# Bringing an expert's up weights in by one DMA per visit in place of a VectorE copy

## The chip, the cores and the metric

The kernel runs on one core of a Trainium2 chip. The metric is the device time of one execution in microseconds, the median of several runs. Engines are named as in the profile: PE is TensorE (PEld its weight loads), DVE is VectorE, ACT is ScalarE, POOL is GpSimd, SP is SyncE, which here only issues DMAs and waits.

## What is computed

64 tiles of 128 rows with 128 features go through an attention layer and then through a layer of 8 experts with 2 of 8 chosen for each row. The change lies in the second layer; in the reference it is

```python
logits = xf @ gate_w + gate_b
probs = softmax(logits)
top2_vals, top2_idx = top_k(probs, 2)
cw = zeros((N, 8)).at[arange(N)[:, None], top2_idx].add(top2_vals)
...
h = gelu(xf @ w1[e] + b1[e])
y = h @ w2[e] + b2[e]
acc = acc + cw[:, e][:, None] * y
```

with the last three lines run for every expert e. N is 8192; w1[e] is 128 x 256, w2[e] is 256 x 128, all in float32. Most rows of cw's columns are zero, so the kernel computes only the products that are needed.

## The kernel before, in words

The first part of the kernel (some 255 us) is the attention layer with the routing. It writes each row to DRAM, sorted by its pair of experts (28 pairs), and ends with a list of 155 visits that VectorE packs into `table` in SBUF (line 1151, semaphore `table_made`). A visit is one tile of 128 sorted rows with one expert; sorted as they are, 64 tiles need 155 visits at most. The list is known only at run time, so every engine reads it into registers, a block of 8 visits at a time (class `Listed`, `values_load` at line 274), and computes addresses from it.

The second part works through the visits, with each engine's order written out by hand:

- POOL gathers the rows of a tile from DRAM (line 432), 36 tiles ahead and then one gather after each `place`. `place` (line 441) writes a finished tile to the output once the visits that touch it are combined.
- VectorE normalises a gathered tile into XN (`prepare`, line 1169), TensorE transposes it (`turn_rows`, line 747) and ScalarE copies it to SBUF (line 568).
- The weights of all 8 experts lie in SBUF in `experts`, loaded at the start of the program by SP: w1 in columns 0 to 255, the first bias b1 in the next 2, then w2, then the second bias b2 in three bfloat16 rows. For visit u VectorE copies the first 258 columns of its expert into `WS[u % 4]` (`stage`, line 1159), as the fixed address that TensorE and ScalarE then read.
- TensorE's `up` (line 756) multiplies the two halves of w1 with the tile; it waits for the transposed tile, for `staged` and for gelu of visit u - 3. ScalarE applies gelu with b1 as its bias (line 559). `down` (lines 767 and 768) multiplies with w2, straight from `experts`, and adds b2 as one more matmul; it waits for gelu and for `combined` of visit u - 4.
- VectorE's `combine` (line 1177) scales the result by the row's weight and adds it to the tile.

VectorE's order in a visit u is: combine(u), stage(u + 4), after an even u prepare(u // 2 + 4), and after the visits 0, 4, 9, 16, 24, 32 and 40 find_rows (lines 1122 to 1126, four instructions), which works out the row numbers for eight further gathers. TensorE's order is up(u + 2), down(u), and after an odd u turn_rows((u - 1) // 2 + 3). SP has nothing to do in this part but to wait for the last output.

Of the kernel before, what the change touches and what calls it, by code (L numbers as in the profile page):

```python
# [24 lines left out]


def bass_gat_moe_kernel(nc, x, xT, adj, w_rows, w_cols, att_cols, gate_w, gate_b, w1, b1, w2, b2,
                        plan, out):
    f32, bf16 = mybir.dt.float32, mybir.dt.bfloat16
    u32, i32, u8 = mybir.dt.uint32, mybir.dt.int32, mybir.dt.uint8  # L30
# [2 lines left out]
    P = 128  # L33
# [4 lines left out]
    E = 8  # L38
    F = 256
    FC = F // P  # L40
# [3 lines left out]
    UNITS = 2 * G + PAIRS - 1  # L44
    UPS, RING = 3, 4
# [11 lines left out]

    CW, NIL, ID, RS, MEAN, VAR, ROW = P, P + E, P + E + 1, P + E + 2, P + E + 3, P + E + 4, P + 2 * E

    B1C, W2C, B2C, EXP = F, F + FC, F + FC + FC * P, F + FC + FC * P + P // 2  # L60
    STAGED = F + FC
    HALF = E // 2
    C_MEM, C_EXPERT = 0, HALF * PAIRS
    C_TILE, C_LOW, C_HIGH = C_EXPERT + HALF, C_EXPERT + HALF + 1, C_EXPERT + HALF + 2
# [22 lines left out]
    with ctx:  # L87
        def sb(name, shape, dt=f32):
            return ctx.enter_context(nc.sbuf_tensor(name, shape, dt))

        def sem(name):
            return ctx.enter_context(nc.semaphore(name))

        def sems(name, n):
            return [sem(f"{name}{i}") for i in range(n)]
# [17 lines left out]
        experts = sb("experts", [P, E, EXP])  # L113
# [25 lines left out]
        p = [sb(f"p{i}", [P, T, P]) for i in range(2)]  # L139
# [37 lines left out]
        table = sb("table", [1, NU // 2], i32)  # L177
        XR = sb("XR", [P, G, ROW])
        XN = [sb(f"XN{i}", [P, P]) for i in range(XNS)]
        WS = [sb(f"WS{i}", [P, STAGED]) for i in range(RING)]  # L180
        gT = [sb(f"gT{i}", [P, FC, P]) for i in range(RING)]
        warm = sb("warm", [P, 1])

# [4 lines left out]
        up_ps, down_ps, xT_ps = bank[0:3], bank[3:7], bank[7]  # L188
# [7 lines left out]
        b2_made, b2_placed = sem("b2_made"), sem("b2_placed")  # L196
        b2_in, expert_in, b2_chain = sem("b2_in"), sem("expert_in"), sem("b2_chain")
# [19 lines left out]
        where_made, sums_made, base_done, listed_made, list_done, table_made = map(  # L217
            sem, ("where_made", "sums_made", "base_done", "listed_made", "list_done", "table_made"))
        row_in = sems("row_in", ROWS_IN)
        xn_m, xT_done, xT_m, staged = sem("xn_m"), sem("xT_done"), sem("xT_m"), sem("staged")  # L220
        up_done, gelu_made, down_done, combined = sem("up_done"), sem("gelu_made"), sem("down_done"), sem("combined")
        y_out = sems("y_out", OUTS)

# [40 lines left out]
        class Listed:  # L264
# [24 lines left out]
            def address(self, *aps):  # L289

                for ap in aps:
                    self.eng.lower_ap(ap)

        def flat(ap):
            return ap.rearrange("p a n -> p (a n)")


        @block.sync
        def _(sp):

            def load(q):

                i, at = q % LOADS, slice(q * T, (q + 1) * T)
                if q >= LOADS:
                    sp.wait_ge(x_in[i], 16 * (q // LOADS))
                    sp.wait_ge(xT_in[i], 16 * (q // LOADS))
                    sp.wait_ge(adj_in[i], 16 * (q // LOADS))
                    sp.wait_ge(h_done, 2 * (q - LOADS + 1))
                sp.dma_start(x_all[:, at, :], x[:, at, :]).then_inc(x_in[i], 16)
                sp.dma_start(xT_in_[i][:], xT[:, at, :]).then_inc(xT_in[i], 16)  # L310
                sp.dma_start(adj_all[:, at, :], adj[:, at, :]).then_inc(adj_in[i], 16)

            for q in range(2):
                load(q)
            sp.dma_start(gw[:], gate_w).then_inc(gate_in, 16)
            sp.dma_start(gbias[:], gate_b.partition_broadcast(P)).then_inc(gate_in, 16)
            sp.dma_start(consts[:], plan).then_inc(plan_in, 16)
            for q in range(2, LOADS):
                load(q)
            sp.dma_start(b2_raw[:, 0, :], b2.rearrange("(r w) -> r w", r=B2P)).then_inc(b2_in, 16)  # L320

            sp.dma_start(experts[:, :, 0:F], w1).then_inc(expert_in, 16)
            sp.dma_start(experts[:, :, W2C:B2C], w2).then_inc(expert_in, 16)
            sp.dma_start(experts[:, :, B1C:W2C], b1).then_inc(expert_in, 16)
            for q in range(LOADS, GROUPS):
                load(q)

            sp.wait_ge(b2_made, 1)
            sp.wait_ge(pool_const, N_CONST)
            for i in range(3):  # L330
                for e in range(E):
                    per = B2P // E
                    sp.dma_start(experts[i:i + 1, e, B2C:EXP].bitcast(bf16), b2_parts[e * per:(e + 1) * per, i, :]).then_inc(b2_placed, 16)


            for i in range(OUTS):
                sp.wait_ge(y_out[i], 16 * (G // OUTS))
# [119 lines left out]
        def _(act):  # L457
# [95 lines left out]
            def gelu(u):  # L553

                act.wait_ge(up_done, u + 1)
                if u >= RING:
                    act.wait_ge(down_done, u - RING + 1)
                for i in range(FC):
                    last = act.activation(gT[u % RING][:, i, :], up_ps[u % UPS][:, i * P:(i + 1) * P], ACT.Gelu,  # L559
                                          bias=WS[u % RING][:, B1C + i:B1C + i + 1])  # L560
                last.then_inc(gelu_made, 1)

            def take_xT(t):
# [7 lines left out]
            for u in range(UNITS):  # L571
                gelu(u)
                if u < AHEAD_XT - 1:
                    take_xT(u + 1)
                elif u % 2 == 1:
                    take_xT((u - 3) // 2 + AHEAD_XT)
# [3 lines left out]
        def _(pe):  # L580
            mm, tr = nc.tensor.matmul, nc.tensor.transpose
# [152 lines left out]
            for i in range(HALF):  # L734
                mm(seven[0:1, 0:NU], codes[:, i:i + 1], listed[:, i, :], start=(i == 0), stop=False)
                last = mm(seven[0:1, 0:NU], codes[:, HALF:HALF + 1], listed[:, i, :], start=False, stop=(i == HALF - 1))
# [12 lines left out]
            def up(u, tile):  # L749

                pe.wait_ge(xT_m, min(u // 2 + 1, G))
                pe.wait_ge(staged, u + 1)
                if u >= UPS:
                    pe.wait_ge(gelu_made, u - UPS + 1)
                for i in range(FC):
                    last = mm(up_ps[u % UPS][:, i * P:(i + 1) * P], WS[u % RING][:, i * P:(i + 1) * P], tile,  # L756
                              start=True, stop=True)
                last.then_inc(up_done, 1)

# [8 lines left out]
                mm(ps, ones[:], b2_rows, start=False, stop=True).then_inc(down_done, 1)  # L768

            visits = Listed(pe, mybir.EngineType.PE)  # L770
            tile_at = lambda u: flat(XT[:, bass.ds(visits.tile(u), 1), :])

            def expert_at(u):

                whole = experts[:, bass.ds(visits.expert(u), 1), :]
                return [flat(whole[:, :, W2C + i * P:W2C + (i + 1) * P]) for i in range(FC)], flat(whole[:, :, B2C:EXP]).bitcast(bf16)

            pe.wait_ge(table_made, 1)
            turn_rows(0)
            for u in range(AHEAD_UP):  # L780
                tile = tile_at(u)
                visits.address(tile)
                up(u, tile)
            for t in range(1, AHEAD_XT):
                turn_rows(t)
            for u in range(UNITS):
                parts, b2_rows = expert_at(u)
                visits.address(*parts, b2_rows)
                if u + AHEAD_UP < UNITS:
                    tile = tile_at(u + AHEAD_UP)  # L790
# [9 lines left out]
        def _(dve):  # L800
# [100 lines left out]
            for hd in range(H):  # L901
                part = slice(hd * HD, (hd + 1) * HD)
                last = dve.tensor_copy(att[part, :].rearrange("p (s h) -> p s h", s=2)[:, :, hd], att_raw[part, :])
# [246 lines left out]
            pack.end()  # L1150
            tt(table[:], packed[:], two[:, :, 1], ALU.add).then_inc(table_made, 1)  # L1151
            dve.wait_ge(table_made, 1)
            dve.wait_ge(expert_in, 16 * 3)
            dve.wait_ge(b2_placed, 16 * 3 * E)

            def stage(u, expert):


                dve.tensor_copy(WS[u % RING][:], expert).then_inc(staged, 1)  # L1159

            def prepare(t):

# [9 lines left out]
            def combine(u, total, weight):  # L1172

                dve.wait_ge(down_done, u + 1)
                if u >= 1:
                    dve.wait_ge(combined, u)
                stt(total, down_ps[u % RING][:, 0:P], weight, total, ALU.mult, ALU.add).then_inc(combined, 1)  # L1177

            visits = Listed(dve, mybir.EngineType.DVE)
            expert_at = lambda u: flat(experts[:, bass.ds(visits.expert(u), 1), 0:STAGED])  # L1180

            def row_of(u):

                row = flat(XR[:, bass.ds(visits.tile(u), 1), :])
                return row[:, 0:P], row[:, CW:ROW][:, bass.ds(visits.column(u), 1)]

            for u in range(RING):
                stage(u, expert_at(u))
            for t in range(AHEAD_XN):
                prepare(t)  # L1190
            for u in range(UNITS):
                total, weight = row_of(u)
                visits.address(total, weight)
                if u + RING < UNITS:
                    expert = expert_at(u + RING)
                    visits.address(expert)
                combine(u, total, weight)
                if u + RING < UNITS:
                    stage(u + RING, expert)
                if u % 2 == 0:  # L1200
                    prepare(u // 2 + AHEAD_XN)
                if u in FIND:
                    find_rows(FIND.index(u) + 1)
# [57 lines left out]
```

## Time and profile before

| | us |
|---|---|
| median of 3 runs | 449.42 |
| lowest and highest run | 449.41, 450.23 |
| the profiled execution, own time | 449.57 |
| its span, first to last instruction | 447.8 |
| PE busy in it | 379.0 |
| DVE busy | 331.9 |
| ACT busy | 295.6 |
| POOL busy | 256.3 |

The profile is of one execution. Times in it count from the span's start; the execution's own time holds 1.8 us more, which lie around the span. A row of instructions gives how often they ran, their busy time and mean duration, and the idle time of the engine just before them with what ended it. "Issue" there means that the engine waited for nothing that the profile shows. The mean granted TensorE clock was 0.953 of full speed.

### The profile page before, as it was taken

How to read it: one execution, taken by the hardware profiler on the slowest of the kernel's cores; microseconds unless marked ns; L12 is line 12 of the kernel's file. 1: busy time of each engine (PE TensorE's matmuls, PEld its weight loads, DVE VectorE, ACT ScalarE, POOL GpSimd, SP SyncE). 2: the span in 40 equal slices, each digit the busy share in tenths (PEclk: the TensorE clock that was granted, in tenths of full speed). 3: DMA queues.
4: the chain of work that ended last, by engine and by line, in shares of the span. 5: the costliest groups of instructions: out<-in, count | busy, mean ns of one | idle time of the engine just before them, and what ended most of it. 6: DMA issues, size and time to landing. Idle time of an engine off the chain costs nothing.

```text
span 447.8 us, 12967 instructions
## 1 busy us (share of the span) xinstructions
PE 379.0 (85%) x3163; PEld 332.5 (74%) x3191; DVE 331.9 (74%) x1774; ACT 295.6 (66%) x874; POOL 256.3 (57%) x311
## 2 busy tenths in 40 slices
PE   6689888889888888988765588788899999999994
PEld 3458777778777676877663268788799999999993
DVE  4365999999999999989867737676666666665552
ACT  1379888888888889888821035565667766776552
POOL 3211335665665566555566567776777777643543
PEclk9558999999999999999988869999999999999999
DMA  7811112222112200000001112221121121101110
GB/s 238 255 61 54 42 54 76 80 70 79 50 51 75 81 28 16 28 27 30 24 31 34 40 53 62 62 62 46 58 59 55 55 59 56 51 31 33 33 36 25
DMA packets 17351, 26.43 MB, mean 59 GB/s; under 512 B 5632, under 2 KB 10112, under 8 KB 17280
## 3 DMA queue, kind: packets, MB, share of 16 engines
q0 software_dynamic: 6144, 13.64, 9.9%
q1 hardware_dynamic: 10704, 11.82, 8.4%
q8 instruction: 30, 0.49, 0.5%
q14 instruction: 41, 0.34, 0.2%
q10 hardware_dynamic: 432, 0.13, 0.1%
HBM read 16.67 MB, written 8.91 MB: 57 GB/s over the span
## 4 chain that ended last, share of the span: by engine, by line
DVE 36%; PE 33%; issue 16%; POOL 7%; ACT 4%; DMA 2%; SPq 1%; POOLq 0%; DVEq 0%; ACTq 0%
PE bank L756 11%; PE bank L767 9%; DVE z L858 8%; POOL out L441 7%; DVE bn L824 4%; PE bank L661 2%; PE bank L646 2%; DVE cols L873 2%; ACT gT L559 2%; DVE outn L934 1%; PE bank L768 1%; PE bank L628 1%; PE bank L616 1%; PE bank L747 1%; DVE rden L929 1%
## 5 line engine op out<-in xcount | busy, mean ns | idle before, releaser
L559 ACT ACTIVATE gT<-bank,WS 128x128 f32<-128x128 f32 x310 | 96.8, 363 | 66.3 <-PE bank L756 66.1
L756 PE MATMUL bank<-x_all,WS 128*128 x620 | 102.8, 289 | 11.9 <-issue 6.1
L1177 DVE SCALAR_TENSOR_TENSOR XR<-bank,XR 128x128 f32 x155 | 54.4, 351 | 63.7 <-PE bank L768 57.4
L756 PEld LDWEIGHTS bank<-x_all,WS 128*128 128x128 f32 x620 | 82.7, 194 | 18.4 <-issue 13.2
L767 PE MATMUL bank<-experts,gT 128*128 x620 | 95.8, 278 | 0.0
L441 POOL DMA_INDIRECT out<-XR x64 | 63.0, 984 | 42.2 <-DVE XR L1177 33.6
L767 PEld LDWEIGHTS bank<-experts,gT 128*128 128x128 f32 x620 | 83.0, 195 | 0.0
L486 ACT ACTIVATE p<-z,nmax 128x128 f32<-128x128 f32 x256 | 81.6, 403 | 1.0 <-PE bank L628 1.0
L383 POOL DMA_INDIRECT rows_by_pair<-R,slot_i x64 | 65.3, 1020 | 16.7 <-issue 14.2
L432 POOL DMA_INDIRECT XR<-rows_by_pair,row_at x64 | 61.6, 962 | 22.7 <-issue 15.5
L646 PE MATMUL bank<-h,pT 128*128 128x132 f32 (+2 forms) x512 | 69.6, 280 | 0.0
L858 DVE CUSTOM_DVE_ANT_0 z<-bank,w 128x128 f32<-128x128 f32 x256 | 58.6, 284 | 10.0 <-ACT w L475 9.8
L646 PEld LDWEIGHTS bank<-h,pT 128*128 128x128 f32 x512 | 64.2, 194 | 0.8
L1159 DVE COPY WS<-experts 128x258 f32 x155 | 49.4, 320 | 1.0 <-DVE table L1151 1.0
L376 POOL TENSOR_TENSOR R<-outn,x_all 128x512 f32<-128x512 f32 x16 | 20.4, 1273 | 38.4 <-DVE outn L934 38.4
L628 PE MATMUL bank<-ident,p 128*128 128x128 f32 x256 | 41.0, 285 | 0.0
L459 ACT ACTIVATE pT<-bank 128x512 f32<-128x512 f32 x64 | 37.9, 592 | 4.7 <-PE bank L646 4.7
L508 ACT ACTIVATE h<-bank,rs 128x160 f32<-128x160 f32 x64 | 21.7, 391 | 27.9 <-PE bank L661 27.8
L475 ACT ACTIVATE w<-bank 128x512 f32<-128x512 f32 x64 | 38.2, 597 | 0.0
L768 PE MATMUL bank<-experts,ones 128*128 x155 | 34.5, 222 | 0.0
L616 PE MATMUL bank<-rows 6*128 6x128 bf16 x256 | 26.5, 226 | 9.0 <-DVE rows L1039 5.5
L628 PEld LDWEIGHTS bank<-ident,p 128*128 128x128 f32 x256 | 31.2, 146 | 0.6 <-issue 0.2
(139 smaller groups left out, 574.5 us busy)
## 6 DMA issues: line engine op xcount, KB each, us to landing
x_all<-in_x SPq DMA_DIRECT2D x16, 256.0 KB, 2.7
xT<-in_xT SPq DMA_DIRECT2D x16, 256.0 KB, 3.2
experts<-in_w SPq DMA_DIRECT2D x2, 1024.0 KB, 8.6
adj_all<-in_adj SPq DMA_DIRECT2D x16, 64.0 KB, 2.9
rows_by_pair<-R,slot_i POOLq DMA_INDIRECT x64, 2.3
XR<-rows_by_pair,row_at POOLq DMA_INDIRECT x64, 2.5
out<-XR POOLq DMA_INDIRECT x64, 2.3
experts<-b_parts SPq DMA_DIRECT2D x24, 0.2 KB
```

The costliest lines, as they stand in the source:

```text
L383: pool.indirect_dma_start(rows_dram, bass.IndirectOffsetOnAxis(ap=slot_i[q % 2][:, t:t + 1], axis=0), R[q % RN][:, t, :].bitcast(i32), Non ...
L432: pool.indirect_dma_start(XR[:, t, :].bitcast(i32), None, rows_dram, bass.IndirectOffsetOnAxis(ap=row_at[:, t:t + 1], axis=0)).then_inc(ro ...
L441: pool.indirect_dma_start(out, bass.IndirectOffsetOnAxis(ap=XR[:, t, ID:ID + 1].bitcast(u32), axis=0), XR[:, t, 0:P], None).then_inc(y_out ...
L486: last = act.activation(p[u % 2][:, t, :], z[u % ZN][:, t, :], ACT.Exp, scale=-1.0, bias=nmax[u % ZN][:, t:t + 1])
L559: last = act.activation(gT[u % RING][:, i, :], up_ps[u % UPS][:, i * P:(i + 1) * P], ACT.Gelu, bias=WS[u % RING][:, B1C + i:B1C + i + 1])
L628: last = tr(pT_ps[u % 2][:, t * P:(t + 1) * P], p[u % 2][:, t, :], ident[:])
L646: last = mm(pv_ps[t // 2][:, at:at + wide], pT[u % 2][:, t, :], values[:, first:first + wide], start=True, stop=True)
L756: last = mm(up_ps[u % UPS][:, i * P:(i + 1) * P], WS[u % RING][:, i * P:(i + 1) * P], tile, start=True, stop=True)
L767: mm(ps, gT[u % RING][:, i, :], parts[i], start=(i == 0), stop=False)
L858: last = dve.tensor_tensor_reduce(z[u % ZN][:, t, :], e_ps[u % 2][:, t * P:(t + 1) * P], w[u % 2][:, t, :], -1.0, FAR, ALU.add, ALU.min, n ...
L1159: dve.tensor_copy(WS[u % RING][:], expert).then_inc(staged, 1)
L1177: stt(total, down_ps[u % RING][:, 0:P], weight, total, ALU.mult, ALU.add).then_inc(combined, 1)
```

## The change

The up weights and the first bias no longer go into `experts`. The host puts both into one array w1 of 8 x 128 x 258, and SP, once the list of visits is there, issues one DMA for each visit: from the expert's block in DRAM, whose address it computes from the list, into `WS[u % 8]`. The ring has eight buffers in place of four, each with a semaphore of its own. From visit 8 on SP waits before the DMA for gelu of visit u - 8, the last reader of the buffer. VectorE's `stage` and the address work for it are gone, `up` waits for the DMA's semaphore, and the waits for w2 and b2, which VectorE held for all, move to TensorE ahead of the visits. w2 is still loaded at the start, and b2 stays in its matmul.

```diff
-    B1C, W2C, B2C, EXP = F, F + FC, F + FC + FC * P, F + FC + FC * P + P // 2
-    STAGED = F + FC
+    B1C, STAGED, STAGES = F, F + FC, 8
+    B2C, EXP = FC * P, FC * P + P // 2
...
-        WS = [sb(f"WS{i}", [P, STAGED]) for i in range(RING)]
+        WS = [sb(f"WS{i}", [P, STAGED]) for i in range(STAGES)]
...
+        def flat1(ap):
+            return ap.rearrange("a p n -> (a p) n")
...
-            sp.dma_start(experts[:, :, 0:F], w1).then_inc(expert_in, 16)
-            sp.dma_start(experts[:, :, W2C:B2C], w2).then_inc(expert_in, 16)
-            sp.dma_start(experts[:, :, B1C:W2C], b1).then_inc(expert_in, 16)
+            sp.dma_start(experts[:, :, 0:B2C], w2).then_inc(expert_in, 16)
...
+            visits = Listed(sp, mybir.EngineType.SP)
+            sp.wait_ge(table_made, 1)
+            for u in range(UNITS):
+                if u >= STAGES:
+                    sp.wait_ge(gelu_made, u - STAGES + 1)
+                sp.dma_start(WS[u % STAGES][:], flat1(w1[bass.ds(visits.expert(u), 1), :, :])).then_inc(staged[u % STAGES], 16)
...
-                                          bias=WS[u % RING][:, B1C + i:B1C + i + 1])
+                                          bias=WS[u % STAGES][:, B1C + i:B1C + i + 1])
...
-                pe.wait_ge(staged, u + 1)
+                pe.wait_ge(staged[u % STAGES], 16 * (u // STAGES + 1))
...
-                    last = mm(up_ps[u % UPS][:, i * P:(i + 1) * P], WS[u % RING][:, i * P:(i + 1) * P], tile,
+                    last = mm(up_ps[u % UPS][:, i * P:(i + 1) * P], WS[u % STAGES][:, i * P:(i + 1) * P], tile,
...
+            pe.wait_ge(expert_in, 16)
+            pe.wait_ge(b2_placed, 16 * 3 * E)
...
-            dve.wait_ge(expert_in, 16 * 3)
-            dve.wait_ge(b2_placed, 16 * 3 * E)
-
-            def stage(u, expert):
-
-
-                dve.tensor_copy(WS[u % RING][:], expert).then_inc(staged, 1)
...
-            for u in range(RING):
-                stage(u, expert_at(u))
...
-                if u + RING < UNITS:
-                    expert = expert_at(u + RING)
-                    visits.address(expert)
                 combine(u, total, weight)
-                if u + RING < UNITS:
-                    stage(u + RING, expert)
```

## Rows read from the trace of the kernel before

**Rows 1.** Busy time by stretch of the visits; columns in the first line.

```profile
core 0: us, PE busy (x) PEld busy (x) DVE busy (x) ACT busy (x) POOL busy (x), PEclk, DMA share, GB/s
...
269.00:324.40 55.40, 47.19 (x410) 44.70 (x409) 38.32 (x132) 32.32 (x107) 41.37 (x43) 1.00 0.21 58
324.40:442.00 117.60, 114.70 (x1014) 110.38 (x1011) 73.71 (x253) 77.68 (x254) 73.30 (x76) 1.00 0.15 46
```

**Rows 2.** Timeline of PEld: start, us, what, idle before and releaser.

```profile
274.55 0.52 PEld L756 LDWEIGHTS bank<-x_all,WS 128*128 128x128 f32 x4 [1.03 <-issue]
...
281.28 0.52 PEld L756 LDWEIGHTS bank<-x_all,WS 128*128 128x128 f32 x4 [1.36 <-ACT x_all L568]
...
290.46 0.52 PEld L756 LDWEIGHTS bank<-x_all,WS 128*128 128x128 f32 x4 [1.51 <-issue]
...
321.10 0.52 PEld L756 LDWEIGHTS bank<-x_all,WS 128*128 128x128 f32 x4 [1.54 <-issue]
...
324.25 0.14 PEld L747 LDWEIGHTS bank<-ident,XN 128*128 128x128 f32 x1
...
350.72 0.52 PEld L756 LDWEIGHTS bank<-x_all,WS 128*128 128x128 f32 x4 [0.22 <-issue]
...
359.32 0.52 PEld L756 LDWEIGHTS bank<-x_all,WS 128*128 128x128 f32 x4 [0.24 <-issue]
...
439.30 0.53 PEld L756 LDWEIGHTS bank<-x_all,WS 128*128 128x128 f32 x4
```

**Rows 3.** Waits of PEld in the visits: us in total, times, longest.

```profile
PEld bank L756 <- issue: 13.2, 23, 1.5
```

**Rows 4.** Timeline of VectorE around the last find_rows, after visit 40.

```profile
318.48 0.42 DVE L1122 TENSOR_TENSOR passed<-consts,seg 128x224 f32<-128x224 f32 x1
...
319.77 0.17 DVE L1126 TENSOR_TENSOR row_at<-skipped,consts 128x8 uint32<-128x8 f32 x1
320.47 0.35 DVE L1177 SCALAR_TENSOR_TENSOR XR<-bank,XR 128x128 f32 x1 [0.53 <-issue]
320.74 0.28 DVE L1159 COPY WS<-experts 128x258 f32 x1
...
321.72 0.34 DVE L1169 TENSOR_SCALAR XN<-XR 128x128 f32<-128x128 f32 x1
```

**Rows 5.** Page, group of the staging copies: busy, mean ns, idle before.

```profile
L1159 DVE COPY WS<-experts 128x258 f32 x155 | 49.4, 320 | 1.0 <-DVE table L1151 1.0
```

**Rows 6.** POOL: its wait for VectorE, and the place that ends its catching up.

```profile
POOL out L441 <- DVE XR L1177: 33.6, 36, 2.5
...
389.51 1.01 POOL L441 DMA_INDIRECT out<-XR  x1 [0.69 <-DVE XR L1177]
```

**Rows 7.** The SP queue: issues of loads, and one line's issues together.

```profile
2.64 0.43 SPq L310 DMA_DIRECT2D xT<-in_xT  x1
...
14.28 2.74 SPq L309 DMA_DIRECT2D x_all<-in_x  x1
...
L333 SPq DMA_DIRECT2D experts<-b_parts x24: 572/573/735, 148.9 to 163.3; - x24
```

**Rows 8.** Start of the visits, and the loads of the visit list (min/median/max ns).

```profile
256.47 1.12 DVE L1159 COPY WS<-experts 128x258 f32 x4 [0.95 <-DVE table L1151]
258.81 0.34 DVE L1169 TENSOR_SCALAR XN<-XR 128x128 f32<-128x128 f32 x1 [1.22 <-DMA XR<-rows_by_pair,row_at]
...
260.32 0.97 PEld L756 LDWEIGHTS bank<-x_all,WS 128*128 128x128 f32 x8 [0.92 <-ACT x_all L568]
...
L274 DVEq TENSOR_LOAD <-table x20: 339/343/593, 255.6 to 435.5; - x20
```

**Rows 9.** Page: rate of the DMAs in 40 slices; landing of the x loads.

```profile
GB/s 238 255 61 54 42 54 76 80 70 79 50 51 75 81 28 16 28 27 30 24 31 34 40 53 62 62 62 46 58 59 55 55 59 56 51 31 33 33 36 25
...
x_all<-in_x SPq DMA_DIRECT2D x16, 256.0 KB, 2.7
```

**Rows 10.** Waits from 8 to 60 us, the one on a DMA.

```profile
PE bank L600 <- DMA gbias<-in_gate_b: 1.0, 1, 1.0
```

More of the change, by code:

```diff
@@ L24, with bass_gat_moe_kernel @@
 from contextlib import ExitStack
-def bass_gat_moe_kernel(nc, x, xT, adj, w_rows, w_cols, att_cols, gate_w, gate_b, w1, b1, w2, b2,
+def bass_gat_moe_kernel(nc, x, xT, adj, w_rows, w_cols, att_cols, gate_w, gate_b, w1, w2, b2,
                         plan, out):
@@ L219, in bass_gat_moe_kernel @@
         row_in = sems("row_in", ROWS_IN)
-        xn_m, xT_done, xT_m, staged = sem("xn_m"), sem("xT_done"), sem("xT_m"), sem("staged")
+        xn_m, xT_done, xT_m = sem("xn_m"), sem("xT_done"), sem("xT_m")
+        staged = sems("staged", STAGES)
         up_done, gelu_made, down_done, combined = sem("up_done"), sem("gelu_made"), sem("down_done"), sem("combined")
@@ L775, in expert_at @@
                 whole = experts[:, bass.ds(visits.expert(u), 1), :]
-                return [flat(whole[:, :, W2C + i * P:W2C + (i + 1) * P]) for i in range(FC)], flat(whole[:, :, B2C:EXP]).bitcast(bf16)
+                return [flat(whole[:, :, i * P:(i + 1) * P]) for i in range(FC)], flat(whole[:, :, B2C:EXP]).bitcast(bf16)
             pe.wait_ge(table_made, 1)
@@ L1179, in _ @@
             visits = Listed(dve, mybir.EngineType.DVE)
-            expert_at = lambda u: flat(experts[:, bass.ds(visits.expert(u), 1), 0:STAGED])
             def row_of(u):
@@ L1244 @@
         "gate_b": ready(L0_ffn_gate_b),
-        "w1": ready(np.asarray(L0_ffn_W1).transpose(1, 0, 2)),
-        "b1": ready(np.asarray(L0_ffn_b1).reshape(E, F // P, P).transpose(2, 0, 1)),
+        "w1": ready(np.concatenate([np.asarray(L0_ffn_W1), np.asarray(L0_ffn_b1).reshape(E, F // P, P).transpose(0, 2, 1)], axis=2)),
         "w2": ready(np.asarray(L0_ffn_W2).reshape(E, F // P, P, P).transpose(2, 0, 1, 3).reshape(P, E, F)),
```

## The prediction, made before the change was run

> **What bounds the kernel now.** I read the windows of the visits first, then the waits of TensorE's weight loads, then the timelines of TensorE and VectorE around one such wait, and last the rows of POOL and of the SP queue. The change touches the visits only, which run from about 255 us to the end. They have two stretches. From 324.4 to 442 us PE is busy 114.7 of 117.6 us: there TensorE sets the pace, and 8 visits take 8.60 us (350.72 to 359.32) [rows 1, 2]. From 269 to 324.4 us the granted clock is 1.00 (2.4 GHz) as in the later stretch, but PE is busy only 47.2 of 55.4 us [rows 1]; 8.2 us are lost there, and that is where the change can earn.
>
> The list of waits files 13.2 us before L756 under "issue", 23 times [rows 3], that is, under no releaser. I don't take that name over. Six of these gaps are long: 1.03 us before 274.55, 1.36 before 281.28, and four of 1.50 to 1.54, the first before 290.46 and the last before 321.10, with some 10.2 us from one to the next [rows 2]. VectorE shows what they are. After visit 40 it runs find_rows, 318.48 to 319.94; then combine of visit 41 starts only at 320.47, and the copy that stages visit 45 runs from 320.74 to 321.02 [rows 4]. TensorE's weight load for visit 45 starts at 321.10 [rows 2], 0.08 us after that copy. So `up` waits for `staged`, and `staged` waits in VectorE's line behind find_rows. The other five gaps stand in the same way behind the find_rows of visits 4, 9, 16, 24 and 32, with the copy's end 0.07 to 0.08 us ahead of the load. The remaining "issue" gaps come once in 8 visits (0.22 and 0.24 us in the steady part [rows 2]), where a new block of the visit list is loaded; the change leaves those.
>
> **The change, part by part.** *The copies go.* 155 copies, 49.4 us of VectorE [rows 5]. In the steady stretch that saves nothing: VectorE is busy 73.7 of 117.6 us there [rows 1], so PE hides it. What is gained is that `up` no longer stands behind find_rows: 1.03 + 1.36 + 4 x 1.515 = 8.45 us, all on TensorE's line, which sets the end.
>
> *What is late next?* VectorE still does find_rows, and TensorE depends on it through `combined` and through `prepare`. The nearest is the transpose: the XN of tile 25 is made from 321.72 for 0.34 us [rows 4], and its turn_rows loads at 324.25 [rows 2]. Without the gap that would be 324.25 - 1.54 = 322.71, still 0.65 us after XN is made, and VectorE itself will be 0.57 us earlier for two copies of 0.28 us fewer. So I take no part of the 8.45 us back. POOL: it waits on L1177 36 times for 33.6 us, and its run of back-to-back places, 1.27 us each, ends at 389.51, where it has caught up with VectorE [rows 6]. With VectorE 8.45 us earlier it catches up later: a tile takes two visits, 2.15 us, so 8.45 / (2.15 - 1.27) = 10 places more, at some 402 us, still 30 us before the end. Nothing lost.
>
> *The DMAs come.* Each visit brings in 128 rows of 1032 bytes, 129 KB. Three costs, of which the trace shows none directly.
> (a) Pace of the SP queue. An issue of the same 128-row form took 0.43 us; 24 small ones came 0.62 us apart (148.9 to 163.3) [rows 7]. To this comes address work: VectorE's first copy began 0.95 us after the table was there, of which the list's load took 0.59, so 0.37 us for address and dispatch; a list load is 0.34 us per 8 visits later on [rows 8], 0.04 per visit. That is 0.84 to 1.03 us per visit; I take 0.85, as the row of the same shape is the nearest, against the 1.075 us that TensorE takes. The bounds lie further apart: below, 0.43, the issue alone; above, 2.74, an issue that stood behind a full queue [rows 7].
> (b) Landing. 256 KB landed 2.7 us after issue [rows 9]. A slot of the ring of eight is free once gelu of visit u - 8 is done, which `up` of visit u - 5 needs anyway; so 5 visits, 5.4 us, are left for 0.85 + 2.7 = 3.55 us. Cost nothing; the cover is 1.8 us.
> (c) The start. The table is there at 255.5; SP needs the same 0.95 us, so the first transfer lands at 256.5 + 2.7 = 259.2 and the second at 260.0. The first `up` loads at 260.32 because the first gathered row arrives just before 258.81 and must be normalised, transposed and copied [rows 8]. So 1.1 us are in hand, and the copies of the first four visits, which end before 258.81, were not on that path: no gain. The early transfers share the DMA engines with the first gathers: at 238 to 255 GB/s, as in the first slices [rows 9], one transfer is 0.53 us. I take 0.3 us, half of one; nothing to 3 us (a whole transfer and its landing late) are the ends.
> At the same rate 155 transfers fill 0.53 of each 1.08 us, beside the 15% to 21% of now [rows 1]: room enough.
>
> *The load at the start of the program.* 1 MB and the small loads of the first bias go out of SP's queue; the load of x behind them took 2.74 us to issue [rows 7]. Gain nothing: between 8 and 60 us the one wait on a DMA is that for gate_b [rows 10], which is issued ahead of them.
>
> **Sum.** 449.57 us is the profiled execution's own time, 447.8 its span. 449.57 - 8.45 + 0.3 = 441.4; the median is 0.15 lower, so **441.3 us**.
>
> **The rivals.**
> *The SP queue becomes the bound (slower).* If SP takes p us per visit, the last `up` can't load before 256.5 + 154 p + 2.7. Now it loads at 439.30 [rows 2], by my sum at 431.2. So p decides from 1.12 on, and from 1.17 on the kernel is slower than before. At p = 1.3 (the 0.62 of the small DMAs with twice the address work taken) the last `up` is at 459.4, 20.1 us later than now: 469.5 us. For it speaks that no DMA with an address from a register stands in this trace on SP; against it, that 0.85 has 0.3 us to go.
> The Trainium skill, DMA: Bandwidth & Descriptors, section Bandwidth, gives 0.95 us for 64 KB and 6.15 us for 1 MB and advises batches of at least 1 MiB; an estimate from that page, between its two points, is 1.3 us for 129 KB if the transfers don't overlap, and by the formula above that would be 469 us. The page measured another issuing path (GpSimd's), and the rate in the trace's first slices [rows 9] speaks against it here.
> *The wait changes its name.* TensorE then stands behind find_rows through `combined` or XN in place of `staged`. For it: the margin above, 0.65 us plus 0.57, is smaller than a gap. If half of each gap comes back, 449.42 - 4.2 + 0.3 = 445.5 us; if all, 449.7.
> *The copy is not the cause.* The profile says "issue", and for 281.28 ACT; then nothing is saved: 449.4 to 449.7 us. Against it: six starts at 0.07 to 0.08 us after a copy's end.
>
> **How the numbers follow.** The forecast has 0.79. SP as bound 0.10, all slower. The renamed wait 0.06, of which 0.04 faster and 0.02 same; the copy not the cause 0.05, same. About 0.2%, 0.9 us, is what a measurement of this kernel can tell from no change. Faster 0.83, same 0.07, slower 0.10. The range goes from 440.2 (the 8.45 us, and 0.8 more if start and list gaps shrink a little) to 444.3 (the start at its upper end of 3 us), which leaves out the rivals with 0.21.
>
> **What would show it.** Right: the gaps before L756 around the six find_rows at 0.3 us or less, PE over 95% busy from 269 us on, some 8.6 us per 8 visits all through, the SP queue waiting for gelu (L559) between issues, POOL's places still waiting for L1177 at the end. Wrong: L756 waiting on the new DMA, in the steady part too, with issues on SP closer than 0.1 us to one another (SP as bound); long gaps before L767 or L747 after find_rows (renamed wait); gaps before L756 as before (other cause); or the first `up` later than 261.5 us.

## The result, and the profile after the change

The changed kernel takes 433.97 us (median of 4 runs, 431.53 to 434.21) against 449.83 us for the kernel before (4 runs, 449.41 to 450.28). The ratio is 0.9653 with a 95% interval of 0.9617 to 0.9689. The direction was forecast, the size was not: 8.1 us were predicted and about 15.9 came, outside the range of 440.2 to 444.3.

The profiled execution took 433.75 us, with a span of 432.0. First the busy times by stretch, from the windows view; columns as in [rows 1]. The first row of each block is visits 8 to 48, the second visits 48 to 154. The changed kernel:

```profile
272.00:314.00 42.00, 42.00 (x383) 41.16 (x381) 26.71 (x84) 30.50 (x101) 31.63 (x35) 1.00 0.70 187
314.00:423.50 109.50, 109.50 (x992) 107.96 (x992) 47.26 (x143) 76.51 (x251) 78.51 (x82) 1.00 0.64 176
```

The kernel before, over the same visits:

```profile
272.50:324.70 52.20, 44.13 (x381) 41.72 (x381) 35.52 (x123) 30.27 (x101) 38.91 (x40) 1.00 0.20 57
324.70:439.30 114.60, 112.17 (x992) 108.26 (x993) 72.33 (x249) 76.38 (x250) 71.49 (x74) 1.00 0.16 46
```

PE is now busy without a gap in both stretches. The 8.1 us in which PE stood idle in visits 8 to 48 are gone, as forecast; but that stretch is 10.1 us shorter, and visits 48 to 154 also went from 114.60 to 109.50 us, which was not forecast. The DMA share rose from 0.16 and 0.20 to 0.64 and 0.70.

The waits of PEld from 256.5 us on answer to [rows 3]:

```profile
PEld bank L597 <- issue: 1.9, 7, 0.3
PEld bank L765 <- ACT x_all L577: 1.5, 2, 0.8
```

`up` is now line 765. Its 13.2 us under "issue" are gone altogether, not only the long gaps. The timeline of PEld in the steady part answers to the last rows of [rows 2]; between the first and the second of these rows lie 8 visits, and again between the second and the third:

```profile
355.77 0.52 PEld L765 LDWEIGHTS bank<-x_all,WS 128*128 128x128 f32 x4
...
364.14 0.52 PEld L765 LDWEIGHTS bank<-x_all,WS 128*128 128x128 f32 x4
...
372.57 0.52 PEld L765 LDWEIGHTS bank<-x_all,WS 128*128 128x128 f32 x4
```

8 visits take 8.37 and 8.43 us where they took 8.60. Four transposes of some 0.09 us each are in that; once they end (the last is at 393.37 us), 8 visits take 8.02 us.

The SP queue and the start, from the view of line 343 and of line 275 (durations min/median/max in ns) and from timelines; they answer to [rows 7, 8]:

```profile
L343 SPq DMA_DIRECT2D WS<-in_w x155: 332/333/1286, 257.4 to 417.2; - x155
...
L275 SPq TENSOR_LOAD <-table x20: 295/300/521, 256.5 to 414.9; - x20
...
256.27 0.22 DVE L1162 TENSOR_TENSOR table<-packed,bank 1x80 int32<-1x80 f32 x1
257.43 4.67 SPq L343 DMA_DIRECT2D WS<-in_w  x8
...
261.41 0.98 PEld L765 LDWEIGHTS bank<-x_all,WS 128*128 128x128 f32 x8 [0.84 <-ACT x_all L577]
```

SP begins 0.94 us after the table, and issues eight transfers without a pause, 0.62 us from start to start with their address work; the ninth, at 263.43 us, is the first that has to wait for a gelu. The first `up` is 4.92 us after the table, against 4.81 before.

### The profile page after: what moved, and what is told of

Its sections match the earlier page's. It is cut to its first block, busy times and chain, and to the rows that moved or that the text cites. A ratio compares the mean times of both kernels' runs of the same rounds, so it can differ in the third digit from the quotient of the medians.

```text
span 432.0 us, 13228 instructions
## 1 busy us (share of the span) xinstructions
PE 382.1 (88%) x3191; PEld 332.1 (77%) x3191; DVE 295.7 (68%) x1619; ACT 295.2 (68%) x874; POOL 255.1 (59%) x311
## 3 DMA queue, kind: packets, MB, share of 16 engines
q0 software_dynamic: 6144, 13.64, 10.5%
## 4 chain that ended last, share of the span: by engine, by line
PE 44%; DVE 36%; issue 10%; POOL 5%; DMA 2%; ACT 1%; SPq 1%; POOLq 0%; DVEq 0%
PE bank L765 14%; PE bank L776 13%; DVE z L869 8%; DVE bn L835 4%; POOL out L450 4%; PE bank L655 3%; PE bank L670 2%; DVE cols L884 2%; PE bank L756 2%; PE bank L637 2%; PE bank L777 2%; DVE outn L945 1%; DVE top L984 1%; PE bank L622 1%; PE bank L625 1%
## 5 line engine op out<-in xcount | busy, mean ns | idle before, releaser
L1181 DVE SCALAR_TENSOR_TENSOR XR<-bank,XR 128x128 f32 x155 | 54.4, 351 | 81.8 <-PE bank L777 77.3
L765 PE MATMUL bank<-x_all,WS 128*128 x620 | 101.4, 287 | 1.1 <-ACT x_all L577 1.1
L450 POOL DMA_INDIRECT out<-XR x64 | 62.2, 972 | 26.5 <-DVE XR L1181 14.9
L869 DVE CUSTOM_DVE_ANT_0 z<-bank,w 128x128 f32<-128x128 f32 x256 | 58.6, 284 | 10.1 <-ACT w L484 9.9
L622 PE MATMUL bank<-mask,identb 128*128 128x512 bf16 x64 | 25.9, 405 | 5.3 <-issue 2.3
L670 PE MATMUL bank<-wu,xT 128*128 128x160 f32 x128 | 28.4, 349 | 1.4 <-ACT h L517 0.8
```

The source lines that it names most:

```text
L450: pool.indirect_dma_start(out, bass.IndirectOffsetOnAxis(ap=XR[:, t, ID:ID + 1].bitcast(u32), axis=0), XR[:, t, 0:P], None).then_inc(y_out ...
L765: last = mm(up_ps[u % UPS][:, i * P:(i + 1) * P], WS[u % STAGES][:, i * P:(i + 1) * P], tile, start=True, stop=True)
L869: last = dve.tensor_tensor_reduce(z[u % ZN][:, t, :], e_ps[u % 2][:, t * P:(t + 1) * P], w[u % 2][:, t, :], -1.0, FAR, ALU.add, ALU.min, n ...
```

## The experiments

Nine more kernels were run, and the changed one again. For all of them I read the same four moments from the timeline of PEld, the weight load of `up` for the first visit, for visits 8 and 48 and for the last (154). Visits 8 to 48 hold the six find_rows that cost; visits 48 to 154 hold none.

| kernel | median us | 0 to 8 | 8 to 48 | 48 to 154 | 0 to 154 |
|---|---|---|---|---|---|
| before | 449.83 | 12.21 | 52.13 | 114.64 | 178.98 |
| changed | 433.97 | 10.53 | 42.07 | 109.50 | 162.10 |
| copies, ring of eight | 439.02 | 9.47 | 48.72 | 110.29 | 168.48 |
| DMA, and unread copies | 437.67 | 10.66 | 46.75 | 109.52 | 166.93 |
| DMA, and a wait for the unread copies | 461.18 | 11.69 | 54.43 | 121.84 | 187.96 |
| before, find_rows first | 449.79 (1) | 12.35 | 43.76 | 114.46 | 170.57 |
| the same, ring of five | 444.51 (1) | 11.48 | 42.17 | 110.42 | 164.07 |
| DMA, ring of four | 457.73 (1) | 11.44 | 47.77 | 124.95 | 184.16 |
| DMA, ring of five | 439.32 (1) | 8.79 | 42.62 | 113.90 | 165.31 |
| DMA in halves | 508.99 (1) | 11.56 | 61.77 | 164.14 | 237.47 |
| b2 on VectorE | 473.87 | 10.77 | 59.39 | 128.48 | 198.64 |
| changed, again | 433.43 | 10.54 | 42.14 | 109.55 | 162.23 |

(1) one run; the others have four. Stretches are of the profiled execution, in us. The runs were made on several chips. Beside the first four experiments of this list the kernel before took 449.48 us, beside the last two 449.12, and beside the rings of five, the ring of four and the halves 446.49 in a single run; so a single time compares to within some 3 us only, and the argument rests on the stretches.

### Copies by VectorE, into a ring of eight

```diff
-        WS = [sb(f"WS{i}", [P, STAGED]) for i in range(RING)]
+        WS = [sb(f"WS{i}", [P, STAGED]) for i in range(STAGES)]
...
-                if u + RING < UNITS:
-                    stage(u + RING, expert)
+                if u + STAGES < UNITS:
+                    stage(u + STAGES, expert)
```

> The kernel before with its VectorE copies kept, but into a ring of eight buffers, copied eight visits ahead in place of four. Theory A (lead): what was lost is that the staged weights came only about 0.25 us before TensorE could use them, so that find_rows (six gaps, 8.45 us) and each load of the visit list (19 gaps of 0.2 to 0.5 us, 6.7 us) showed; who moves the bytes does not matter. Then 8 visits take 8.4 us as in the changed kernel, first to last up is 162 to 166 us in place of 179.0, and the time is 434 to 438 us. Theory B (load): what was lost is VectorE's time for 155 copies, in its line or at its port to SBUF; then first to last up stays near 179 us and the time near 449.5 us.

439.02 us, ratio to before 0.9763 (0.973 to 0.9795), and 168.48 us from first to last `up`: both a little outside what theory A allowed. No DMA, every copy still on VectorE, and 10.5 of the changed kernel's 16.9 us between first and last `up` are there. In the part after find_rows theory A holds nearly whole: 110.3 against 109.5 us. Around find_rows it does not: 48.7 against 42.1 us. The first row below is the last instruction of the find_rows after visit 32, the second the `up` of visit 40 behind it; the others are from the lists of waits of PEld and of PE in the visits.

```profile
306.88 0.18 DVE L1126 TENSOR_TENSOR row_at<-skipped,consts 128x8 uint32<-128x8 f32 x1
...
310.52 0.52 PEld L756 LDWEIGHTS bank<-x_all,WS 128*128 128x128 f32 x4 [0.69 <-ACT x_all L568]
...
PEld bank L756 <- ACT x_all L568: 6.4, 8, 1.2
...
PE bank L756 <- DVE WS L1159: 2.1, 3, 1.1
PE bank L747 <- DVE XN L1169: 1.4, 2, 0.8
```

The copies are not late: from visit 8 on each ends 2.7 us or more before the load of its `up`, so the row that names WS names the wrong releaser. What is late is XN, which VectorE makes behind find_rows. Six gaps of 0.3 to 1.2 us stand before the `up` of visits 12, 16, 24, 32, 40 and 48, and five of these are visits whose `up` has a load of the visit list ahead of it. At visit 40 XN of a later tile ends at 309.16 us; TensorE's sequencer, which stood at that tile's transpose, goes on 0.05 us later, loads the list from 309.67 and gets to the `up` at 310.52. That `up` needs neither that tile nor the copy of it by ScalarE which the row names: the list load shows because the sequencer was held up. A stretch at half clock is also in the 48.7 (granted clock 0.96 between 270.8 and 319.5 us, 3.4 us of it at 1.2 GHz). So theory B has a share around find_rows, and only there.

### The DMA, and copies that nobody reads

```diff
+            def stage(u, expert):
+
+                dve.tensor_copy(CP[u % RING][:], expert).then_inc(copied, 1)
...
                 combine(u, total, weight)
+                if u + RING < UNITS:
+                    stage(u + RING, expert)
```

> The changed kernel, with VectorE's 155 copies put back at their old places, into buffers that nothing reads; nobody waits for them. Theory A (lead): the copies hide again, 8 visits take 8.4 us, the time stays at 433 to 436 us. Theory B (load): the time goes back most of the way to 449 us, as VectorE's line and its find_rows are as long as before.

437.67 us, ratio 0.9747 (0.9689 to 0.9805): between the two theories, nearer to A but outside its 433 to 436. It parts by stretch in the same way: 109.52 us after find_rows, the changed kernel's own value, and 46.75 around them, 4.7 more. The windows view shows the two stretches:

```profile
270.60:317.30 46.70, 43.05 (x382) 41.28 (x380) 35.76 (x125) 30.88 (x102) 35.60 (x37) 1.00 0.64 175
317.30:426.80 109.50, 109.46 (x991) 107.95 (x992) 72.34 (x252) 76.17 (x249) 75.82 (x78) 1.00 0.62 173
```

In the second VectorE is busy 72.3 us, 25 more than in the changed kernel, and PE's 109.5 us don't move. VectorE's busy time as such was worth nothing there; around find_rows the copies cost 4.7 us even where nobody waits for them. XN stands behind them: before the gaps it ends 0.05 to 0.6 us ahead of its transpose, where the changed kernel has 1.0 us or more, and the six gaps before the `up` of visits 12, 16, 24, 32, 40 and 48 add up to 4.6 us.

### The DMA, and a wait for the unread copies

```diff
                 pe.wait_ge(staged[u % STAGES], 16 * (u // STAGES + 1))
+                pe.wait_ge(copied, u + 1)
```

> As the run before, but up also waits for the copy of its visit (which it doesn't read), as in the kernel before; the weights still come by DMA into the ring of eight. Theory A (lead): the wait alone brings back the six gaps at find_rows and the gaps at the list loads, first to last up is 177 to 180 us and the time 448 to 451 us. Rival C (source): TensorE gains from weights that come by DMA, as for instance list gaps that go because SBUF is read less by VectorE; then a part of the 16 us stays and the time is 440 us or less.

461.18 us, ratio 1.0268 (1.022 to 1.0316). The wait brings both kinds of gap back, with the weights still coming by DMA, and rival C falls: the six long ones stand before visits 9, 14, 21, 29, 37 and 45 as in the kernel before (1.0 to 1.6 us), and every list load shows again (0.4 to 0.7 us). But first to last `up` took 187.96 us where 177 to 180 were expected and the kernel before takes 178.98. PE's wait for the copies, and the two wait instructions of its sequencer (min/median/max ns):

```profile
PE bank L767 <- DVE CP L1172: 9.4, 8, 1.8
...
L763 PEldq EVENT_SEMAPHORE  x155: 51/51/51, 262.7 to 450.6; - x155
...
L765 PEldq EVENT_SEMAPHORE  x152: 51/51/51, 266.3 to 450.7; - x152
```

`up` has two wait instructions here where the kernel before has one. The second starts 0.105 us (median) after the first, and the load of `up` 0.025 us after the second ends. With the copy only just in time, the second wait has little to hide in: 154 times 0.105 us would be 16 us, the most that it could cost, and 9.0 came. This reading of the excess is argued, not tried by itself. (The other 2.6 us of the time are the table, which this execution made at 258.10 us.) The rows of 51 ns also say that the length of such a record is no measure of a wait: here each record begins after the wait is over.

### find_rows ahead of the visits, with the ring of four and then of five

```diff
-    FIND = (0, 4, 9, 16, 24, 32, 40)
+    FIND = ()
...
+            for i in range(1, G // CHUNK):
+                find_rows(i)
             for u in range(RING):
                 stage(u, expert_at(u))
```

> The kernel before with all eight find_rows ahead of the first visit, nothing else changed. It parts the two terms. Theory A: the six long gaps go (8.45 us) while the list gaps of 0.2 to 0.5 us stay, since staged still comes 0.25 us ahead; 8 visits take 8.6 us throughout, first to last up is about 170.5 us. Seven find_rows of about 1.8 us put off the first up by some 10 to 12.7 us, so the time is 451 to 454 us. Rival D: the list gaps are an after-effect of find_rows; then they go too, 8 visits take 8.4 us and first to last up is 164 us or less.

First to last `up` took 170.57 us, as expected to a tenth. Visits 8 to 48 lost 8.37 us (52.13 to 43.76), which is the 8.45 us of the six gaps; visits 48 to 154 stayed (114.64 and 114.46). The list gaps stand as before, every 8 visits, so rival D falls:

```profile
PEld bank L756 <- issue: 6.3, 17, 0.5
...
342.57 0.52 PEld L756 LDWEIGHTS bank<-x_all,WS 128*128 128x128 f32 x4 [0.34 <-issue]
...
351.20 0.52 PEld L756 LDWEIGHTS bank<-x_all,WS 128*128 128x128 f32 x4 [0.20 <-issue]
```

The time, 449.79 us, is lower than expected, because a find_rows took some 1.48 us when they ran in a row, and the first `up` came 9.1 us later after the table, not 10 to 12.7.

The next kernel adds the fifth buffer for the copies (RING to STAGES = 5 in the lines of the first experiment).

> As the run with find_rows ahead of the visits, and the copies go into a ring of five, so that staged comes one visit (1.05 us) earlier. Theory A (lead): the list gaps of 0.2 to 0.5 us go too, with copies by VectorE and no DMA: 8 visits take 8.4 us in place of 8.6 to 8.8, first to last up is 162 to 166 us in place of 170.6, and the time some 6 us less than 449.8: 442 to 446 us. Rival E: the list gaps belong to VectorE's copies themselves (their reads of experts, or the list that VectorE loads beside TensorE); then 8 visits take 8.6 to 8.8 us as before and the time stays at 449 to 451 us.

8 visits take 8.29 and 8.58 us in the rows below, first to last `up` 164.07 in place of 170.57, the time 444.51. Of the list gaps two of 0.15 us or more are left from visit 8 on, the longer one in the last row: they go with copies, without a DMA, by one visit more of lead, and rival E falls.

```profile
340.77 0.52 PEld L756 LDWEIGHTS bank<-x_all,WS 128*128 128x128 f32 x4
...
349.06 0.52 PEld L756 LDWEIGHTS bank<-x_all,WS 128*128 128x128 f32 x4
...
357.64 0.52 PEld L756 LDWEIGHTS bank<-x_all,WS 128*128 128x128 f32 x4 [0.22 <-issue]
```

### The DMA with a ring of four and of five

```diff
-    B1C, STAGED, STAGES = F, F + FC, 8
+    B1C, STAGED, STAGES = F, F + FC, 4
```

The second kernel has a 5 in this place.

> The changed kernel with a ring of four. The DMA for visit u can then start only when gelu of visit u - 4 is done, some 2.8 us before up of visit u at 1.05 us a visit. Theory A: the DMA takes 2.7 us from issue to landing and some 0.3 us from the wait to the issue, so up waits for it by a little every time: four visits per 4.3 to 4.7 us, first to last up 166 to 182 us, the time 438 to 454 us. Rival F: the DMA lands in 2.2 us or less, as the gathers do; then nothing changes and the time is 432 to 434 us.

> The changed kernel with a ring of five: 3.85 us from gelu of visit u - 5 to up of visit u. Theory A: 3 us are enough, 8 visits take 8.4 us and the time is 431.5 to 435 us. If it is slower than 436 us, the DMA with its issue takes over 3.85 us here.

457.73 and 439.32 us. With four buffers four visits take 4.78 us (184.16 / 154 x 4), just outside what theory A allowed, and F falls. Not each visit waits: the load of `up` stands within 0.15 us of the landing of its weights in 29 of 147 visits, and the idle time before these is 18 of the 22 us that the ring of four costs. The landings scatter: from issue to landing it is 2.4 us at the median, but 1.9 to 4.2 (by the last landing record of each transfer; some records are missing). Two rows of the ring of four, from the waits of PEld and of PE:

```profile
PEld bank L765 <- issue: 15.9, 27, 2.1
...
PE bank L765 <- DMA WS<-in_w: 3.2, 3, 1.9
```

Here too the profile files most of a wait for a semaphore under "issue". With five the visits after 48 still lose 4.4 us; the lead of 3.9 us (median, from gelu's end to the `up` that uses the buffer again) is not always enough, against the expectation: landings take up to 4.4 us there, and 12 of 147 visits stand within 0.15 us of theirs. (Its table was made 2.3 us later than the changed kernel's, which is also in the 439.32.) With eight no `up` from visit 8 on comes less than 1.8 us after its landing.

### The DMA in two halves

```diff
-                sp.dma_start(WS[u % STAGES][:], flat1(w1[bass.ds(visits.expert(u), 1), :, :])).then_inc(staged[u % STAGES], 16)
+                for a in range(0, P, P // 2):
+                    sp.dma_start(WS[u % STAGES][a:a + P // 2, :], flat1(w1[bass.ds(visits.expert(u), 1), a:a + P // 2, :])).then_inc(staged[u % STAGES], 16)
...
-                pe.wait_ge(staged[u % STAGES], 16 * (u // STAGES + 1))
+                pe.wait_ge(staged[u % STAGES], 32 * (u // STAGES + 1))
```

> The changed kernel with each visit's weights brought by two DMAs of 64 rows, so that the SP queue issues twice as often. At the start of the changed kernel nine issues took 6.33 us, 0.70 us each with their address work. By the prediction's formula the last up can't load before 256.5 + 154 p + 2.7 us; with p of 1.25 to 1.40 the last up is at 452 to 475 us and the time 462 to 485 us: the SP queue becomes the bound. Rival G: a half issues in much less than a whole (0.45 us with its address), p stays under 1.05 and the time is 432 to 436 us.

508.99 us. SP is the bound (it waits for gelu only 1.4 us in all, in 5 waits), and by more than expected: 1.54 us a visit (237.47 / 154), 0.77 per issue. The expectation's 0.70 us had a wait for gelu in it; without that the changed kernel's issues came every 0.62 us. The issue of a half took longer than that of a whole:

```profile
L344 SPq DMA_DIRECT2D WS<-in_w x310: 294/468/1614, 257.8 to 496.5; - x155
...
PEld bank L766 <- issue: 61.2, 108, 2.4
```

0.468 us at the median, against 0.333 in the changed kernel. That is not for want of a pause: the changed kernel's first eight issues came without one too and took 0.333 us, all but the first, and here the fourth already took 0.468. Why a half takes longer stays open. With p from SP's own issues, (496.5 - 257.8) / 154.5 = 1.545 us, the prediction's formula gives the last `up` at 256.84 + 0.95 + 154 x 1.545 + 2.7 = 498.4 us; it was at 498.74.

### The second bias on VectorE

With TensorE without a gap, the next step was to take work off it.

```diff
-                mm(ps, ones[:], b2_rows, start=False, stop=True).then_inc(down_done, 1)
+                last.then_inc(down_done, 1)
...
+                stt(total, b2_row, weight, total, ALU.mult, ALU.add).then_inc(added, 1)
+                dve.wait_ge(down_done, u + 1)
+                dve.wait_ge(added, u + 1)
```

> The changed kernel, in which TensorE now stands at its own pace (8.37 us for 8 visits) and VectorE waits for it 77 us in the visits. The second bias leaves its matmul (155 x 0.11 us of TensorE's line, 17 us) and VectorE adds it, weighted, in an instruction of its own ahead of each combine, from a copy of all b2 rows on all partitions. Theory A, with TensorE as the only bound: 8 visits take 7.5 us after the find_rows, and the time falls to some 420 us. Rival H: VectorE becomes the bound, with some 0.35 + 0.35 + 0.18 us a visit and its waits, as in the run with copies put back, where the find_rows stretch took 9 us for 8 visits: then 8 visits take 8 to 8.6 us, over 9 us around find_rows, and the time is 430 to 440 us.

473.87 us, ratio 1.0542 (1.049 to 1.0593): a clear miss for theory A, and worse than H. 8 visits take about 9.7 us even after find_rows. From the waits between 256 and 430 us:

```profile
DVE XR L1183 <- DVE XR L1186: 24.3, 60, 0.8
...
PEld bank L768 <- ACT x_all L580: 22.9, 31, 1.1
PEld bank L759 <- DVE XN L1176: 8.1, 14, 1.3
```

VectorE became the bound by its waits for itself: the b2 instruction waits for the combine before it, and the combine for the b2 instruction, 24.3 us in 60 waits for the first kind. Its waits for TensorE are 1.1 us in all. XN comes late behind them, and TensorE waits for it.

### The changed kernel again

> The changed kernel once more, on the same chip as the run beside it. Before the visits nothing of it differs that TensorE waits for, so what its runs differ by is the start and the stretches at half clock: 431 to 435 us.

433.43 us (431.87 to 434.9), ratio 0.9648 (0.9593 to 0.9702). First to last `up` is the same to 0.15 us; the table was made at 255.08 us in its profile and at 256.50 in the first one. No version that was tried beats the changed kernel.

## Why the prediction was wrong

**The step that failed** is this: "The remaining 'issue' gaps come once in 8 visits ..., where a new block of the visit list is loaded; the change leaves those." They went, 6.8 us that the sum had at nothing (the range left 0.8 us for them and the start together); its own sign of being right, "some 8.6 us per 8 visits all through", came out at 8.37. I had priced the long gaps by asking who came late, and the short ones by what instruction stood in them; I did not ask why a list load of 0.33 us showed at all. It showed because `staged` came only 0.25 us (median of visits 48 to 154) before the load of its `up`, so that TensorE's sequencer, which stands in that wait, could hardly run ahead. The sequencer's wait before `up`, which holds `staged` and gelu, in the kernel before, with find_rows first and a ring of five, and in the changed one (min/median/max ns):

```profile
L754 PEldq EVENT_SEMAPHORE  x152: 51/51/2332, 263.6 to 439.1; - x152
```

```profile
L754 PEldq EVENT_SEMAPHORE  x152: 51/51/51, 274.4 to 433.7; - x152
```

```profile
L763 PEldq EVENT_SEMAPHORE  x152: 51/51/51, 264.8 to 423.0; - x152
```

Once the wait is long satisfied when the sequencer gets to it, most of the list load lies beside the matmuls before it. That one visit more of lead removes the gaps with the copies kept is shown by the ring of five. That it works through the sequencer's lead is borne out by when its records start. From the list load to the load of `up` the sequencer takes 0.77 us or more, in the kernel before and in the changed one alike. But where the gaps show, the list load starts only 0.15 to 0.24 us ahead of the last weight load of b2 before that `up` (medians of visits 56 to 120: 0.24 in the kernel before, 0.17 with find_rows first, 0.15 with the wait for unread copies), and where they are gone or nearly so, 0.4 to 0.5 us (0.42 in the ring of five, 0.45 in the ring of eight copies, 0.50 in the changed kernel, 0.51 with unread copies).

Point by point, with the two profiled executions (449.57 and 433.75 us, 15.8 apart):

| term | predicted us | measured us | from |
|---|---|---|---|
| six gaps at find_rows | -8.45 | -8.37 | visits 8 to 48, before against find_rows first |
| list gaps | 0 | -6.8 | 43.76 to 42.07, and 114.64 to 109.50 |
| visits 0 to 8 | 0 | -1.7 | 12.21 to 10.53 |
| first `up` after the table | +0.3 | +0.1 | 4.81 to 4.92 |
| table made | 0 | +1.0 | 255.51 to 256.50 |
| after the last `up` | 0 | 0.0 | 8.51 and 8.50 |

- *The gaps at find_rows* were right, in cause and size, and the reading that the profile's "issue" hid a wait for `staged` was too. (The one before 281.28 is filed under ACT and so is not among the 13.2 us.)
- *The list gaps* are the missed term. 6.8 us is nearly all of the error; the 19 gaps of the kernel before add up to 6.7, of which 0.5, before visit 8, falls in the next row.
- *Visits 0 to 8* were not in the sum. 0.5 of the 1.7 us is that list gap. The rest goes with the granted clock, 0.72 in the kernel before and 0.84 in the changed one: 6.8 and 3.4 us at 1.2 GHz, the rest at 2.4. The rows are of the two kernels, the one before first:

```profile
260.32:272.53 12.21, 11.02 (x67) 10.07 (x67) 6.33 (x22) 6.16 (x21) 8.24 (x10) 0.72 0.20 56
```

```profile
261.41:271.93 10.52, 9.32 (x66) 8.84 (x67) 5.00 (x16) 5.61 (x20) 6.57 (x8) 0.84 0.64 176
```

  It was 0.84 again in the changed kernel's second profile, and 0.68 to 1.00 in the other runs. With one profile of the kernel before, whether the change has a part in it stays open.
- *The table* was not in the sum either. The windows of the changed kernel and of the one before, over the tail of the routing:

```profile
220.00:256.50 36.50, 23.04 (x128) 15.98 (x128) 24.05 (x116) 6.09 (x14) 20.80 (x24) 0.73 0.11 35
```

```profile
222.50:255.50 33.00, 18.75 (x130) 12.98 (x129) 24.09 (x116) 6.10 (x14) 20.82 (x24) 0.89 0.12 39
```

  0.73 against 0.89, for the same work of VectorE and POOL. The changed kernel made its table at 256.50 us in one profile and at 255.08 in another, so the 1.0 us is not the change's doing. The spread of some 3 us between its eight runs goes with the granted clock: 0.952 to 0.955 over the whole program in the three of 431.5 to 432.5 us, 0.940 to 0.944 in the five of 433.8 to 434.9.
- *VectorE and what is late next.* The saving of 155 copies was priced at nothing in the steady part: right, by the run with unread copies (109.52 us with, 109.50 without). Around find_rows it was not nothing: 4.7 us would come back with them. The sum didn't need this term, since the copies do go; but the "renamed wait", which had 0.06, is what the ring of eight copies and the unread copies ran into. The margin was read rightly: 0.65 us without and 1.22 with the 0.57 us of fewer copies were priced for XN of tile 25, 0.56 (unread copies) and 1.33 (changed kernel) came. The 0.57 us were needed: with 0.56 us the list load behind the transpose shows, with 1.33 it does not.
- *The SP queue.* 0.85 us a visit was taken, 0.62 measured at the start, far from the 1.17 at which the kernel would be slower. The rival's formula was right to within 1 us in the run with halves. Its p of 1.3 was added up wrongly, 0.62 with twice 0.37 is 1.36; and that the issue of 2.74 us stood behind a full queue is a reading that no run tried. The estimate of 1.3 us from the Trainium skill, DMA: Bandwidth & Descriptors, section Bandwidth, for transfers that don't overlap does not apply here. The trace moved one such transfer per 1.05 us at 64% of the DMA engines' time (16% in the kernel before, without them), and at the start SP issued one per 0.62 us.
- *Landing and ring.* 2.7 us was taken for the landing; in the changed kernel it is 2.6 us at the median and 4.7 at most. The cover was 7.0 us (from gelu's end to `up`, median), not 5.4, since gelu ends 1.4 us after the load of its `up`. It was needed more than I thought: the price was 3.55 us, a lead of 3.9 us is not always enough, and the ring of four, with 3.2 us at the median, costs 22 us.
- *The range.* With the start at its end of 3 us its upper bound is 449.42 - 8.45 + 3 = 444.0 us, not 444.3; the 0.3 us of the start were counted as well.
- *POOL* still waits for VectorE at the end (L1181, 14.9 us in 26 waits, against 33.6 in 36), and costs nothing, as forecast.

## What to carry to other kernels

When an operand arrives just in time on every step, its producer's delays show whole, and so does each bit of sequencer work on the consumer that would else be hidden; count both terms before pricing a deeper lead. A gap that the profile files under "issue" is worth a look at what ended within 0.1 us before it. Most of this gain is depth and not the DMA: 10.5 of the 16.9 us came with a ring of eight and the copies in place, and one more buffer recovered the list gaps. The DMA was needed to take the copies out of VectorE's way around find_rows, and it paid in full only with a ring deep enough for more than 4 us of issue and landing. And a margin that is enough for TensorE's array may not be enough for its sequencer, whose list load and address work (0.77 us here) must lie ahead of the array's next step to be hidden.

## What was not expected of the hardware

- A second wait instruction before `up`, behind one for a semaphore that came just in time, went with 9.0 us more from first to last `up` than the kernel before has.
- An issue of a DMA with a computed address took 0.333 us on SP, less than the 0.43 us of most loads at the program's start; for half the rows it took 0.468 us at the median and up to 1.6.
- Two dependent VectorE instructions on the same tile, each waiting for the other's semaphore, took 1.12 us a visit (between 399.78 and 400.90 us of the run with b2 on VectorE, with no XN between), where each is 0.35 us long.
- A gap before an `up` was filed under an instruction that this `up` doesn't need: before visit 40 in the ring of eight copies under ScalarE's copy of a later tile.
